# Second attention: eight groups of two heads, chunks of 128 keys, and a step order of two at a time

### Which function is being tuned?

```python
q = _split_heads(query_modal @ Wq.T + bq)
k = _split_heads(key_value_modal @ Wk.T + bk)
v = _split_heads(key_value_modal @ Wv.T + bv)
scale = HEAD_DIM ** (-0.5)
scores = jnp.einsum('bhnd,bhmd->bhnm', q, k) * scale
attn = jax.nn.softmax(scores, axis=-1)
x = jnp.einsum('bhnm,bhmd->bhnd', attn, v)
x = x.transpose(0, 2, 1, 3).reshape(query_modal.shape)
return x @ Wo.T + bo
...
x = x + jnp.tanh(g_xattn[1]) * _L1_xattn_ref(_layernorm(x, axis=-1), ctx_1024, ...)
```

### What does the change do?

The heads are in 8 groups of two rather than 6 of three, so a group has 16 value columns and a column of ones (17 wide, no padding), 112 columns of probabilities move instead of 168, and both rounds have four groups. Chunks have 128 keys, the last one 92. The step loop goes by two: two scores, one unit, the value products of the two steps before, then all other units of both steps; ACT takes two exponentials and then the units of both steps. DVE's selection of a head's own rows goes from three terms to two.

```diff
-NG = 6
-GW = 3 * T
+NG = NPAIR
+GW = 2 * T
...
+    VW = 2 * HD + 1
...
-        val = [sp.sb(f"val{u}", [KC, NCH, NG, 32]) for u in range(2)]
-        prob = [sp.sb(f"prob{u}", [KC, NG * GW]) for u in range(2)]
+        val = [sp.sb(f"val{u}", [P, NCH, NG, VW]) for u in range(2)]
+        prob = [sp.sb(f"prob{u}", [P, QW]) for u in range(2)]
...
-                for j in range(NCH):
-                    g = NCH * b + j
+                def scores(j):
+                    g, n = NCH * b + j, min(P, S - P * j)
...
+                    if has(b, 1, B) or j >= 2:
+                        pe.wait_ge(s_exp, g - 1)
+                    for p in range(NPAIR):
+                        last = nc.tensor.matmul(psS[0:n, j % 2, p // 4, PW * (p % 4):PW * (p % 4) + PW],
+                                                kst[u][:, p, P * j:P * j + n], qst[u][:, PW * p:PW * p + PW],
+                                                start=True, stop=True)
+                    last.then_inc(s_S, 1)
+
+                def weighted(j):
...
+                    for G in range(NG):
+                        r, s = G % 4, G // 4
+                        last = nc.tensor.matmul(psO[32 * r:32 * r + VW, GW * s:GW * s + GW],
+                                                val[uu][0:n, jj, G, :], prob[jj % 2][0:n, GW * G:GW * G + GW],
+                                                start=(jj == 0 and s == 0), stop=(jj == NCH - 1),
+                                                skip_group_check=True)
+                    last.then_inc(s_PV, 1)
+
+                for j in range(0, NCH, 2):
                     if has(b, 0, B - 1):
...
-                    waiting = list(units[j])
-                    if j < 10 and waiting:
+                        scores(j)
+                        scores(j + 1)
+                    waiting = units[j] + units[j + 1]
+                    if waiting:
                         form(waiting.pop(0))
                     if (j > 0 and has(b, 0, B - 1)) or (j == 0 and has(b, 1, B)):
...
-                            if G == 4 and j < 10 and waiting:
-                                form(waiting.pop(0))
...
+                        weighted(j - 2)
+                        weighted(j - 1)
                     for unit in waiting:
                         form(unit)
...
+                def exponentials(j):
+                    g, n = NCH * b + j, min(P, S - P * j)
+                    act.wait_ge(s_S, g + 1)
+                    if has(b, 1, B) or j >= 2:
+                        act.wait_ge(s_PV, g - 1)
+                    nc.scalar.activation(prob[j % 2][0:n, :].rearrange("p (a q) -> p a q", a=2),
+                                         psS[0:n, j % 2, :, 0:QW // 2], ACT.Exp).then_inc(s_exp, 1)
+
+                for j in range(0, NCH, 2):
                     if has(b, 0, B - 1):
...
-                    for unit in units[j]:
+                        exponentials(j)
+                        exponentials(j + 1)
+                    for unit in units[j] + units[j + 1]:
...
-                            nc.scalar.copy(dst[:, :, 0:NG - 1, 0:24],
-                                           got[:, :, 0:whole].rearrange("p r (g e) -> p r g e", e=24))
-                            nc.scalar.copy(dst[:, :, NG - 1, 0:HD], got[:, :, whole:C]).then_inc(s_free[unit.bank], 1)
+                            parts = ((P, 0, 2),) if idx < 5 else ((P, 0, 1), (S - P * (NCH - 1), 1, 2))
+                            for n, r0, r1 in parts:
+                                got = unit.ps[0:n, C * r0:C * r1].rearrange("p (r g e) -> p r g e", r=r1 - r0, g=NG)
+                                copied = nc.scalar.copy(val[w][0:n, 2 * idx + r0:2 * idx + r1, :, 0:2 * HD], got)
+                            copied.then_inc(s_free[unit.bank], 1)
...
-                        for r in (1, 2):
-                            dve.wait_ge(s_do, 3 * (b - 1) + r)
-                            v.scalar_tensor_tensor(out=mine[:], in0=sums[:, :, r, :], scalar=own[:, r:r + 1],
-                                                   in1=mine[:], op0=ALU.mult, op1=ALU.add).then_inc(s_do, 1)
+                        dve.wait_ge(s_do, 2 * (b - 1) + 1)
+                        v.scalar_tensor_tensor(out=mine[:], in0=sums[:, :, 1, :], scalar=own[:, 1:2],
+                                               in1=mine[:], op0=ALU.mult, op1=ALU.add).then_inc(s_do, 1)
```

More of the change, by code:

```diff
@@ L907, in attention @@
         woT = sp.sb("woT", [P, 2, C])
-        sel, own = sp.sb("sel", [P, 3, P]), sp.sb("own", [P, 3])
+        sel, own = sp.sb("sel", [P, 2, P]), sp.sb("own", [P, 2])
         qmask = sp.sb("qmask", [SR, QW], BF16)
@@ L937, in attention @@
         mparts = sp.sb("mparts", [PW, 3, NPAIR], BF16)
-        sums = sp.sb("sums", [P, 2, 3, T])
+        sums = sp.sb("sums", [P, 2, 2, T])
         mine, recip, attn = (sp.sb(n, [P, 2, T]) for n in ("mine", "recip", "attn"))
@@ L1160, in form @@
                         for r in range(2):
-                            c0 = KC * (2 * idx + r)
-                            last = nc.tensor.matmul(R[0:KC, C * r:C * r + C], ctxT[w][:, c0:c0 + KC], wvT[:],
+                            c0 = P * (2 * idx + r)
+                            n = min(P, S - c0)
+                            last = nc.tensor.matmul(R[0:n, C * r:C * r + C], ctxT[w][:, c0:c0 + n], wvT[:],
                                                     start=True, stop=True)
@@ L1165, in form @@
                         pe.wait_ge(s_ou, b)
-                        for r in range(3):
+                        for r in range(2):
                             last = nc.tensor.matmul(R[:, 0:2 * T].rearrange("p (s t) -> p s t", s=2),
-                                                    sel[:, r, :], sums[:, :, r, :], start=(r == 0), stop=(r == 2))
+                                                    sel[:, r, :], sums[:, :, r, :], start=(r == 0), stop=(r == 1))
                     elif kind == "out":
@@ L1178, in form @@
                     last.then_inc(s_full, 1)
-                for j in range(NCH):
-                    g = NCH * b + j
-                    if has(b, 0, B - 1):
[L1183 to L1194, removed]
-                    waiting = list(units[j])
-                    if j < 10 and waiting:
+                def scores(j):
+                    g, n = NCH * b + j, min(P, S - P * j)
+                    if isinstance(b, int) and b == 0 and j == 0:
+                        pe.wait_ge(s_ones, 32)
+                    if j == 0:
+                        pe.wait_ge(s_qs, b + 1)
+                        the_unit(b - 1, "rows").read(pe)
+                    if has(b, 1, B) or j >= 2:
[5 more added lines that the diff above has]
+                    last.then_inc(s_S, 1)
@@ new lines, in weighted @@
+                def weighted(j):
+                    jj, uu = (j, u) if j >= 0 else (NCH + j, w)
+                    n = min(P, S - P * jj)
+                    pe.wait_ge(s_exp, NCH * b + j + 1)
+                    if jj == 0:
+                        the_unit(b - 1, "values", 5).read(pe)
+                        if has(b, 1, B):
+                            pe.wait_ge(s_ou, b)
+                    for G in range(NG):
[5 more added lines that the diff above has]
+                    last.then_inc(s_PV, 1)
@@ L1197, in body @@
+                for j in range(0, NCH, 2):
+                    if has(b, 0, B - 1):
+                        scores(j)
+                        scores(j + 1)
+                    waiting = units[j] + units[j + 1]
+                    if waiting:
                         form(waiting.pop(0))
                     if (j > 0 and has(b, 0, B - 1)) or (j == 0 and has(b, 1, B)):
[L1200 to L1205, removed]
@@ L1206, in body @@
-                        for G in range(NG):
-                            r, s = G % 4, G // 4
-                            if G == 4 and j < 10 and waiting:
-                                form(waiting.pop(0))
[L1210 to L1213, removed]
@@ L1214, in body @@
-                        last.then_inc(s_PV, 1)
+                        weighted(j - 2)
+                        weighted(j - 1)
                     for unit in waiting:
@@ L1264, in body @@
                                 act.wait_ge(s_PV, NCH * b)
-                            got = unit.ps[0:KC, 0:2 * C].rearrange("p (r c) -> p r c", r=2)
-                            dst, whole = val[w][:, 2 * idx:2 * idx + 2], 24 * (NG - 1)
-                            nc.scalar.copy(dst[:, :, 0:NG - 1, 0:24],
-                                           got[:, :, 0:whole].rearrange("p r (g e) -> p r g e", e=24))
-                            nc.scalar.copy(dst[:, :, NG - 1, 0:HD], got[:, :, whole:C]).then_inc(s_free[unit.bank], 1)
+                            parts = ((P, 0, 2),) if idx < 5 else ((P, 0, 1), (S - P * (NCH - 1), 1, 2))
[3 more added lines that the diff above has]
+                            copied.then_inc(s_free[unit.bank], 1)
             steps(act, body, queries)
@@ L1277, in _ @@
```

(16 more changed lines are left out.)

### What did one profiled run look like?

One profiled execution on the slowest core, in us unless ns is written; L12 is line 12 of the kernel. 1 busy time (PEld: TensorE's weight loads), 2 busy tenths in 40 slices (PEclk: granted clock), 3 DMA queues, 4 the chain that ended last, 5 costly groups with the idle time before them and its releaser, 6 DMA issues. The chain is left out here.

```text
span 1754.2 us, 35426 instructions
## 1 busy us (share of the span) xinstructions
PE 1347.2 (77%) x12060; PEld 836.6 (48%) x12061; DVE 1073.9 (61%) x2324; ACT 635.4 (36%) x1163; POOL 438.6 (25%) x359
## 2 busy tenths in 40 slices
PE   4788850790339989999999999999999999704870
PEld 3455540560115545555555555555555556502650
DVE  4455550113646867878778787887878878541332
ACT  2111110340204445454454545445454454501330
POOL 0000007005413223323232232322323221052006
PEclk9899965895569999999999999999999999856995
DMA  5688821533576877676777767767677774021112
GB/s 157 194 280 271 265 62 36 146 99 83 154 176 136 216 144 145 140 143 137 144 138 139 149 137 145 135 136 153 138 142 138 133 152 82 3 85 39 46 40 60
DMA packets 281975, 233.35 MB, mean 133 GB/s; under 512 B 64902, under 2 KB 267278, under 8 KB 281804
## 3 DMA queue, kind: packets, MB, share of 16 engines
q1 hardware_dynamic: 277020, 223.61, 56.1%
q0 software_dynamic: 4096, 6.83, 1.4%
q10 hardware_dynamic: 816, 2.36, 0.3%
HBM read 178.94 MB, written 54.30 MB: 133 GB/s over the span
## 5 line engine op out<-in xcount | busy, mean ns | idle before, releaser
L1348 DVE TENSOR_REDUCE at_mx<-at_psR 112x1 f32<-112x500 f32 x768 | 505.7, 675 | 49.6 <-PE at_psR L1157 25.0
L1251 ACT ACTIVATE at_prob<-at_psS 125x896 f32<-125x896 f32 x384 | 352.2, 917 | 201.2 <-PE at_psS L1191 199.8
L1210 PE MATMUL at_psO<-at_prob,at_val 125*32 125x168 f32 x4608 | 351.4, 317 | 0.4 <-ACT at_prob L1251 0.3
L1157 PE MATMUL at_psR<-at_kst,at_qmx 96*112 96x500 bf16 x768 | 308.8, 403 | 5.0 <-DVE at_mx L1348 1.0
L1191 PEld LDWEIGHTS at_psS<-at_qst,at_kst 120*125 120x125 bf16 x3072 | 221.4, 138 | 63.6 <-issue 53.8
L1191 PE MATMUL at_psS<-at_qst,at_kst 120*125 120x112 bf16 x3072 | 248.1, 224 | 1.9 <-DVE at_qst L1363 1.3
L1409 POOL TENSOR_TENSOR at_kparts<-at_krest,at_zeros 128x500 bf16<-128x500 f32 x95 | 129.4, 1362 | 426.2 <-DVE at_krest L1334 426.2
L1210 PEld LDWEIGHTS at_psO<-at_prob,at_val 125*32 125x32 f32 x4608 | 125.5, 108 | 178.7 <-issue 161.5
L1267 ACT COPY at_val<-at_psR 125x240 f32<-125x240 f32 x192 | 69.0, 359 | 296.1 <-PE at_psR L1162 296.1
L1157 PEld LDWEIGHTS at_psR<-at_kst,at_qmx 96*112 96x112 bf16 x768 | 98.2, 128 | 136.8 <-issue 117.3
L1149 PE MATMUL at_psR<-at_ctxT,at_wkT 128*128 128x500 f32 x192 | 105.8, 635 | 47.0 <-DMA at_ctxT<-in_ctxT 33.4
(11 more groups left out here) (245 smaller groups left out, 1514.3 us busy)
## 6 DMA issues: line engine op xcount, KB each, us to landing
k_parts<-at_kparts SPq DMA_DIRECT2D x288, 125.0 KB
at_kst<-k_parts SPq DMA_DIRECT2D x96, 375.0 KB, 6.7
va_side<-in_ctx SPq DMA_DIRECT2D x32, 768.0 KB, 7.4
va_ctxT<-in_ctxT SPq DMA_DIRECT2D x16, 1500.0 KB, 10.4
at_ctxT<-in_ctxT SPq DMA_DIRECT2D x32, 750.0 KB, 5.2
at_kst<-k_parts SPq DMA_DIRECT2D x96, 250.0 KB, 7.4
at_kst<-k_parts SPq DMA_DIRECT2D x96, 125.0 KB, 8.1
ff_w<-in_L_w SPq DMA_DIRECT2D x32, 256.0 KB, 2.7
```

What stands on the lines that cost most here:

```text
L1157: last = nc.tensor.matmul(R[0:PW, 0:KT], qmx[w][:, PW * p:PW * p + PW], kst[w][0:SR, p, KT * i:KT * i + KT], start=True, stop=True)
L1210: last = nc.tensor.matmul(psO[32 * r:32 * r + 32, GW * s:GW * s + GW], val[uu][:, jj, G, :], prob[jj % 2][:, GW * G:GW * G + GW], start=(j ...
L1251: nc.scalar.activation(prob[j % 2][:, 0:QW].rearrange("p (a q) -> p a q", a=2), psS[0:KC, j % 2, :, 0:QW // 2], ACT.Exp).then_inc(s_exp, 1)
L1348: v.reduce_max(mx[:, i, p:p + 1], R[0:PW, 0:KT], axis=AX_X).then_inc(freed, 1)
```

### How long did it take before?

| | us |
|---|---|
| median of three executions | 1752.32 |
| the profiled execution, its own time | 1756.41 |
| its span in the trace | 1754.2 |
| PE busy over the span | 1347.2 (77%) |
| DVE busy | 1073.9 (61%) |
| ACT busy | 635.4 (36%) |
| from 1000 to 1100 us: PE, DVE, ACT busy | 96.70, 78.05, 51.24 |
| same stretch: granted PE clock, share of DMA time | 1.00, 0.73 |

### What was expected?

PE was taken to set the pace before, with DVE close behind; DVE's 23.0 us of work plus about 6 us idle gave 29.1 us per turn, 1.7 less, about 53 us over 31 turns: 1700 us, range 1645 to 1745.

### Faster or slower?

New time over old: 1.0897, so slower.

The changed kernel took 1914.93 us (median of four executions, 1910.6 to 1916.24) against 1754.84 us before (also four, one more than above): a ratio of 1.0897, with a 95% interval of 1.0849 to 1.0945. It is 160 us slower. The profiled execution has a span of 1911.3 us.

The account below looks back on a forecast made before the run.

Parts of the forecast that it names:

- value products fall from 0.83 to 0.45 us a step: PE in the second attention: 112 columns and back-to-back steps shorten value products to 0.45 us, saving 4.5 us per turn.
- PE alone would come to about 25 us per turn: PE, second attention: shorter value products and perhaps 1 us from the dropped split leave about 25 of 30.8 us.
- DVE would come from 24.0 to 23.0 us of work per turn: DVE, second attention: one of two 817 ns updates and a third of a 506 ns copy go each turn.
- 6 us or a little more: DVE's idle time per turn in the second attention, against 6.8 us before; held to be mostly structural.
- keys wait behind two exponentials: ACT reads key units only behind two exponentials of 917 ns, so keys reach DVE about 1 us later.
- The update taken out: DVE: one of two updates per turn, priced at 817 ns, in the step from 24.0 to 23.0 us.
- The way to the other side: Units burst behind value products, three banks starve DVE: six pairs cost 6 us per turn, about 1885 us; chance 0.12 (slower).
- The forecast of 1700 us: Whole kernel with both parts of the change: 1700 us, range 1645 to 1745, chance 0.76 of over 1% faster.

### Why was the prediction wrong?

**The main cause.** The step order by pairs, not the new groups, made the kernel slower. With the groups and chunks alone it took 1696.34 us (ratio 0.965); with the order alone 1978.97 us (1.127); with both 1914.93 us (1.090). In time per turn (the work on one batch element), the order costs 6.9 to 7.0 us and the groups gain 1.9 to 2.0 us, each with or without the other.

**Where the order's 7 us lie.** The first and largest part is a chain between the engines. At the start of a turn of the changed kernel it looks like this (timeline: start, us, engine, line, what, idle before and releaser):

```profile
1112.10 0.99 PE L1208 MATMUL at_psO<-at_prob,at_val 128*17 128x112 f32 x32
1112.78 1.73 ACT L1259 ACTIVATE at_prob<-at_psS 128x896 f32<-128x896 f32 x2 [3.38 <-PE at_psO L1208]
...
1114.39 1.25 ACT L1272 ACTIVATE at_kparts<-at_psR,at_bk 128x500 bf16<-128x500 f32 x2
1115.20 0.74 DVE L1344 SCALAR_TENSOR_TENSOR at_krest<-at_psR,at_bk,at_kparts 128x500 f32<-128x500 f32 x1 [1.64 <-ACT at_kparts L1272]
...
1115.99 0.42 PE L1158 MATMUL at_psR<-at_kst,at_qmx 96*112 96x500 bf16 x1 [1.72 <-DVE at_krest L1344]
```

Read it downwards. PE does two value steps; only when the first is done does a buffer of probabilities come free, and ACT, idle for 3.38 us, does both exponentials; only behind them does it read the key unit; then DVE can finish that unit, and PE, after 1.72 us without work, forms the next unit. In the kernel before, the exponential started when its scores were there. With four buffers of probabilities instead of two the changed kernel took 1817.39 us at the same mean clock of 0.91: this chain is 98 us of the 160, or 3.1 us per turn. Its size depends on what else is in the order: with three units instead of one ahead of the value products in both, the same two buffers more are worth 239 us (1990.46 to 1751.57).

The second part is TensorE's clock. In the middle turns it was granted in full before the change and with the new groups in the old order; with steps in pairs and two buffers it was not (0.93 with the order alone, 0.91 in the changed kernel). Single turns, first two of the changed kernel, then two with four buffers, then two with four buffers and three units ahead of the value products instead of one (start and end, length, busy times of PE, weight loads, DVE, ACT and GpSimd, then the granted clock, third from the end):

```profile
1039.70:1075.44 35.74, 27.49 (x352) 18.03 (x352) 24.33 (x40) 14.11 (x23) 9.29 (x7) 0.95 0.60 120
1075.44:1113.16 37.72, 30.06 (x352) 19.37 (x352) 24.24 (x40) 14.12 (x23) 9.29 (x7) 0.86 0.64 129
```

```profile
723.65:754.71 31.06, 25.67 (x352) 16.81 (x352) 23.73 (x40) 14.40 (x23) 9.33 (x7) 1.00 0.73 142
1024.49:1058.53 34.04, 28.78 (x352) 18.76 (x352) 23.70 (x41) 14.52 (x22) 9.33 (x7) 0.90 0.66 134
```

```profile
980.02:1010.96 30.94, 24.99 (x351) 16.55 (x351) 23.59 (x41) 14.39 (x22) 9.32 (x7) 1.00 0.68 142
1168.29:1201.55 33.26, 27.88 (x351) 18.46 (x351) 23.75 (x41) 14.39 (x22) 9.33 (x7) 0.90 0.63 128
```

With four buffers the turn grows by 3.0 us from the full clock to 0.90, and PE's busy time by 3.1. The changed kernel has no middle turn at the full clock. Drawn on in a straight line from 37.72 at 0.86 and 35.74 at 0.95, such a turn would take 34.6 us, which is an estimate. Then its mean middle turn, 36.7 us against 29.2 with the groups in the old order, is 2.1 us of clock, 3.6 us of chain (34.6 to 31.0) and 1.8 us of rest (31.0 to 29.2).

The rest lies in DVE's feed and at the end of a turn. With four buffers at the full clock DVE still waits 3.3 us per turn for maxima, against 0.8 before the change. Three units first brought that to 2.2 us, but the wait for the last value products rose from 3.0 to 4.0 us, and the turn stayed at 30.9 us. That this kernel took 1751.57 us, 66 us less than with one unit first, comes nearly all from the clock, at 1.00 in most of its turns. The split into chain, clock and rest beyond the 98 us was read from traces, not tested by itself.

The Trainium skill, Perfetto Trace Analysis, Optimization Strategy, says that the same gap over and over on the engine that should be saturated can mean that there isn't enough SBUF or PSUM for the next tile, so too few buffers. The trace agrees for one gap of PE, the 1.72 us above: from 700 to 1300 us PE waited there 17 times, 29.1 us in all, and with four buffers this wait is no longer in the list of PE's waits. Another stayed, the wait for DVE to finish maxima (23.8 and 22.2 us).

**The forecast point by point.**

- That value products fall from 0.83 to 0.45 us a step: right, two steps held PE from 1103.19 to 1104.08 us. But it takes both parts of the change: the value products are busy 351 us in all before, 277 with the groups alone, 266 with the order alone and 197 with both.
- That PE alone would come to about 25 us per turn: right at the full clock (25.0 to 25.7 us busy with four buffers). In the changed kernel it was 28.7, at a mean clock of 0.91, for which the forecast had no term.
- That DVE would come from 24.0 to 23.0 us of work per turn: it came from 25.1 to 24.3. The 24.0 was read from 100 us that hold 3.2 turns, and in which DVE was less busy than on average (78.05 against 80.5 of 100). The update taken out was priced at the mean of two, 817 ns. It was the cheap one: the update that remains has a mean of 1301 ns, so 2 x 817 - 1301 = 333 ns went.
- That DVE's idle time would be "6 us or a little more" per turn: this step failed. It was 12.4 us, against 6.1 before. The forecast had seen that keys wait behind two exponentials and priced it at about 1 us; DVE waited 2.4 us per turn for them. It took the start of the exponentials to be free, where two buffers tie it to the value products; it let the three banks carry DVE through the pair (5.1 us of waits for maxima); and it had no term for the clock.
- The way to the other side was named: DVE starving through every pair for want of units, 1 us more per pair, 1885 us. That is 6 us more idle time per turn than forecast, and 6.3 were measured, so the size is nearly right; the measured 1915 is 30 us beyond it. The mechanism is right only in small part: the chain through ACT and the clock, which it didn't hold, are most of the loss. Its chance of 0.12 was too low for a trace in which DVE was busy 78 to 81% and PE fed it from three banks.
- The forecast of 1700 us fits the groups alone (1696), for which it wasn't made: that is chance.

**How the clock fell.** Windows of the changed kernel around the chain above show it (granted clock third from the end):

```profile
1102.00:1107.00 5.00, 3.89 (x74) 2.76 (x74) 3.47 (x10) 2.15 (x4) 0.00 (x0) 1.00 0.59 196
1107.00:1109.00 2.00, 1.30 (x38) 1.05 (x39) 1.10 (x1) 1.32 (x2) 0.00 (x0) 0.95 1.12 205
1109.00:1112.00 3.00, 3.00 (x16) 1.44 (x13) 0.00 (x0) 0.40 (x1) 0.00 (x0) 0.50 1.14 192
```

After waits of 0.71 and 0.70 us for DVE and ACT, PE goes on at half speed, 1.2 GHz, and the 16 score matmuls take 1.73 us instead of 0.95. So the order of steps brings waits, and with them came the lower clock, which adds to them. What exactly tips it isn't shown: with four buffers, three turns at 1.00 (661.65 to 754.71 us) and three at 0.90 (1024.49 to 1126.79 us) hold the same waits of PE, 3.7 us for maxima and 4.4 us for the rows in both.

### What carries over to other kernels?

Before steps are grouped by two, count the buffers between the engines: a pair that fills all buffers of a stage turns an overlap into a chain, here 3.1 us per batch element until there were four. Work moved ahead of a long stretch pays only once nothing else waits behind that stretch: the same edit cost 76 us with two buffers and gained 66 with four. Before such a gain is put down to a wait that shrank, compare single turns at the same granted clock; here that left 0.1 us per turn of 2.0. And when a change has two parts, price each by itself: one was worth 3.5% and the other cost 12.7%.

### What did the runs show of the hardware?

The short updates of DVE took four to five times as long beside GpSimd. In the changed kernel, at the start of a middle turn and then in the last turn, where GpSimd has no work left:

```profile
1116.11 1.58 POOL L1419 TENSOR_TENSOR at_kparts<-at_krest,at_zeros 128x500 bf16<-128x500 f32 x1 [19.83 <-DVE at_krest L1344]
...
1116.44 1.32 DVE L1327 TENSOR_SCALAR at_mine<-at_sums,at_own 128x112 f32<-128x112 f32 x1
...
1117.80 1.30 DVE L1329 SCALAR_TENSOR_TENSOR at_mine<-at_sums,at_own,at_mine 128x112 f32<-128x112 f32 x1
1117.83 1.14 POOL L1422 TENSOR_TENSOR at_kparts<-at_krest,at_kparts 128x500 bf16<-128x500 f32 x1
```

```profile
1671.72 0.28 DVE L1327 TENSOR_SCALAR at_mine<-at_sums,at_own 128x112 f32<-128x112 f32 x1
1672.04 0.34 DVE L1329 SCALAR_TENSOR_TENSOR at_mine<-at_sums,at_own,at_mine 128x112 f32<-128x112 f32 x1
```

Both long ones end 0.07 to 0.13 us after the GpSimd operation beside them (1117.69 and 1118.97 us), as if they had to wait for it. The Trainium skill, SBUF — State Buffer, Who interferes with whom, says that a DVE instruction with two inputs in SBUF contends with a GpSimd instruction that reads SBUF, as its second input comes through the read interface that both share, and that this contention is an exclusive lock. The trace agrees in that the update ends just behind the GpSimd operation and in the size, 1.30 against 0.34 us for the update with two inputs; by the records that one started 0.03 us ahead of the GpSimd operation, which is too close to tell the order.

Narrow weights overlapped as wide ones did: with 17 columns in a strip of 32, the 32 matmul records of two value steps, of 258 to 271 ns each, took 0.96 us together. One round of four groups between two units held PE 0.32 us at 112 moving columns and 17 weight columns (groups alone), and 0.42 us at 168 and 32 (before). Weights 32 wide at 112 columns weren't run, so the width by itself has no price here.

TensorE's clock can differ between turns that hold the same instructions and the same waits: with four buffers such a turn took 31.1 us at 1.00 and 34.0 us at 0.90.
